# Layer 0 attention rewritten as one stage, with four heads in 32-row groups of TensorE

### Which function is being tuned?

```python
def _L0_attn_ref(x, W_qkv, b_qkv, W_out, b_out):   # x [2, 1024, 128], 16 heads of 8
    qkv = (x @ W_qkv + b_qkv).reshape(B, T, 3, H, Dh).transpose(2, 0, 3, 1, 4)
    q, k, v = (qkv[0], qkv[1], qkv[2])
    ...
    q = q * cos + rotate_half(q) * sin
    k = k * cos + rotate_half(k) * sin
    scale = 1.0 / np.sqrt(Dh)
    attn = jax.nn.softmax(jnp.einsum('bhqd,bhkd->bhqk', q, k) * scale, axis=-1)
    out = jnp.einsum('bhqk,bhkd->bhqd', attn, v)
    out = out.transpose(0, 2, 1, 3).reshape(B, T, C)
    return out @ W_out + b_out
```

### What was edited?

The three stages become one. The queries and keys are projected and rotated as before, but their high and low parts stay in the core's memory. A matmul with a 0/1 matrix ("spread") puts the rows of four heads into four groups of 32 rows: 8 rows each of high, high and low parts for the keys, of high, low and high parts for the queries, and a row for the maximum. A unit is four heads and 512 queries of one sequence (16 units). Its 32 maxima matmuls take 32 rows each, head after head, and go to three single banks in turn; VectorE reduces them. The negated maxima are transposed by TensorE into a spare row of the shifted queries. Scores are made for two heads at a time into a pair of banks, and one exponential takes the pair. The products of the four heads go to four 32-column groups, 512 columns each. The result is transposed once a unit, scaled into the rows of all heads, and the output projection is done once for each 512 tokens over all 128 channels, with the bias, in place of a projection for each head. Below, the load, rotation and value projection are left out of the diff.

```diff
--- before.py
+++ after.py
@@ -2260,7 +2260,6 @@
     with ExitStack() as ctx:
         per = Persistent(nc, ctx)
-        load_stage(nc, per, t["L0_attn_x"], t["ident"])
         parts = [
             lambda: layer0_attention(nc, per, t),
             lambda: layer0_ffn(nc, per, t),
@@ -2277,13 +2276,472 @@
 def layer0_attention(nc, per, t):
-    with ExitStack() as ctx:
-        heads = SmallHeads(nc, Held(nc, ctx, "L0"))
-        small_qkv_stage(nc, per, "L0_qkv", heads, t["L0_attn_W_qkv"], None, t["L0_attn_b_qkv"],
-                        (t["rotation"], t["cos"], t["sin"]))
-        attention_stage(nc, per, "L0_attn", "small", H8, D8, D8 ** -0.5,
-                        t["L0_attn_W_out"].rearrange("(h d) o -> d h o", d=D8), heads=heads)
-    norm_stage(nc, per, "L0_norm0", per.acc, per.x_rows, bias=t["L0_attn_b_out"])
+    UNITS = 16
+    LEAD = 8
+    LAG = 2
+    KEPT = 4
+    SCALE = D8 ** -0.5
+    STEPS = [(0, 0), (0, 1), (1, 0), (1, 1), (0, 2), (0, 3), (1, 2), (1, 3)]
+    def e_order():
+        yield from (("stack", 0, i) for i in range(4))
+        yield "final", 0
+        for u in range(UNITS):
+            for s in range(8):
+                yield from (("exp", u, s, k) for k in range(2))
+                yield from after_step(u, s)
+        yield "cols", 3
+    def after_step(u, s):
+        if u % 2 == 0 and 1 <= s <= 4 and u // 2 + 1 < UNITS // 2:
+            yield "stack", u // 2 + 1, s - 1
+        if s == 6 and u + 1 < UNITS:
+            yield "final", u + 1
+        if s == 5 and u in (9, 11, 15):
+            yield "cols", {9: 0, 11: 1, 15: 2}[u]
+    def maxima_at(u, s):
+        first = 32 * (u + 1) + 4 * s + LEAD
+        return [divmod(n, 32) for n in range(first, first + 4) if n < 32 * UNITS]
+    def m_order():
+        yield from (("max", *divmod(n, 32)) for n in range(32 + LEAD))
+        for u in range(UNITS):
+            for s in range(8):
+                yield from (("max", *n) for n in maxima_at(u, s))
+                if s == 3 and u:
+                    yield "turn", u - 1
+                if s == 6 and u in (9, 11, 15):
+                    yield "rows", {9: 0, 11: 1, 15: 2}[u]
+        yield "turn", UNITS - 1
+        yield "rows", 3
+    e_at = {use: n for n, use in enumerate(e_order())}
+    m_at = {use: n for n, use in enumerate(m_order())}
+    RING = 2
+    M_RING = 3
...
+        values = st.sb("values", [P, TILES, H8, 32])
+        keys = st.sb("keys", [P, 2, SEQ], F32R)
+        queries = st.sb("queries", [P, 2, SEQ], F32R)
+        shifted = st.sb("shifted", [P, 2, HALF], F32R)
+        probs = st.sb("probs", [P, KEPT * 4, HALF])
+        part_max = st.sb("part_max", [P, 2, 4, 4, 2])
+        neg_max = st.sb("neg_max", [P, 2, 4, P], F32R)
+        out_cols = st.sb("out_cols", [P, 2, HALF])
+        recip = st.sb("recip", [P, 2, 16])
+        o_cols = st.sb("o_cols", [P, 2, HALF])
+        ps = st.ps("ps", [P, 8, HALF])
...
+        def e_bank(n):
+            return ps[:, 3 + 2 * (n % RING), :]
+        def m_banks(n):
+            return ps[:, n % M_RING, :]
+        outs = ps[:, 7, :]
...
+            def stack(Q, i):
+                b, g = divmod(Q, 4)
+                n = e_at["stack", Q, i]
+                rows, cols = slice(32 * g, 32 * g + 32), slice(b * SEQ + (i % 2) * HALF, b * SEQ + (i % 2 + 1) * HALF)
+                x = "kq"[i // 2]
+                pe.wait_ge(low_ready, STEPS.index((i // 2, 2 * b + i % 2)) + 1)
+                at_least(pe, e_drained, n - RING + 1)
+                hi, lo = (2, 3) if x == "k" else (0, 1)
+                nc.tensor.matmul(e_bank(n), spread[rows, hi, :], parts[x + "h"][rows, cols], start=True, stop=False)
+                nc.tensor.matmul(e_bank(n), spread[rows, lo, :], parts[x + "l"][rows, cols],
+                                 start=False, stop=True).then_inc(e_filled, 1)
+            def final(u):
+                b, g, half = parts_of(u)
+                n = e_at["final", u]
+                rows = slice(32 * g, 32 * g + 32)
+                cols = slice(b * SEQ + half * HALF, b * SEQ + (half + 1) * HALF)
+                at_least(pe, e_drained, n - RING + 1)
+                nc.tensor.matmul(e_bank(n), spread[rows, 0, :], parts["qh"][rows, cols], start=True, stop=False)
+                nc.tensor.matmul(e_bank(n), spread[rows, 1, :], parts["ql"][rows, cols], start=False, stop=False)
+                pe.wait_ge(max_joined, u + 1)
+                for j in range(4):
+                    last = nc.tensor.matmul(ps[:, 3 + 2 * (n % RING), j * P:(j + 1) * P], neg_max[:, u % 2, j, :], ident_r[:, :],
+                                            start=False, stop=j == 3)
+                last.then_inc(e_filled, 1)
+            def maximum(u, j):
+                b, g, half = parts_of(u)
+                q, part, h = j // 8, (j // 4) % 2, j % 4
+                n = m_at["max", u, j]
+                if j == 0 and half == 0:
+                    pe.wait_ge(e_drained, e_at["stack", u // 2, 3] + 1)
+                at_least(pe, m_drained, n - M_RING + 1)
+                rows = slice(32 * h, 32 * h + 32)
+                nc.tensor.matmul(m_banks(n), queries[rows, (u // 2) % 2, half * HALF + q * P:half * HALF + (q + 1) * P],
+                                 keys[rows, (u // 2) % 2, part * HALF:(part + 1) * HALF],
+                                 start=True, stop=True).then_inc(m_filled, 1)
+            def scores(u, s, k):
+                n = e_at["exp", u, s, k]
+                if s == 0 and k == 0:
+                    pe.wait_ge(e_drained, e_at["final", u] + 1)
+                at_least(pe, e_drained, n - RING + 1)
+                for h in (2 * k, 2 * k + 1):
+                    rows = slice(32 * h, 32 * h + 32)
+                    last = nc.tensor.matmul(ps[:, 3 + 2 * (n % RING) + h % 2, :], keys[rows, (u // 2) % 2, s * P:(s + 1) * P],
+                                            shifted[rows, u % 2, :], start=True, stop=True)
+                last.then_inc(e_filled, 1)
+            def products(u, s):
+                b, g, half = parts_of(u)
+                if s == 0:
+                    at_least(pe, out_saved, u)
+                pe.wait_ge(e_drained, e_at["exp", u, s, 1] + 1)
+                for h in range(4):
+                    last = nc.tensor.matmul(outs[32 * h:32 * h + 32, :], values[:, b * QB + s, 4 * g + h, :],
+                                            probs[:, (s % KEPT) * 4 + h, :], start=s == 0, stop=s == 7,
+                                            skip_group_check=True)
+                last.then_inc(values_done, 1)
+            def turn(u):
+                n = m_at["turn", u]
+                pe.wait_ge(out_saved, u + 1)
+                at_least(pe, m_drained, n - M_RING + 1)
+                for j in range(4):
+                    last = nc.tensor.transpose(m_banks(n)[:, j * P:(j + 1) * P], out_cols[:, u % 2, j * P:(j + 1) * P],
+                                               per.ident[:, :])
+                last.then_inc(m_filled, 1)
...
+            pe.wait_ge(sin_done, 8)
+            pe.wait_ge(spread_ready, 2)
+            pe.wait_ge(v_copied, CHUNKS)
+            for i in range(4):
+                stack(0, i)
+            for n in range(32 + LEAD):
+                maximum(*divmod(n, 32))
+            final(0)
+            for u in range(UNITS):
+                for s in range(8):
+                    ahead = maxima_at(u, s)
+                    scores(u, s, 0)
+                    for j in ahead[0:2]:
+                        maximum(*j)
+                    scores(u, s, 1)
+                    for j in ahead[2:4]:
+                        maximum(*j)
+                    if s >= LAG:
+                        products(u, s - LAG)
+                    elif u:
+                        products(u - 1, s + 8 - LAG)
+                    for use in after_step(u, s):
+                        if use[0] == "stack":
+                            stack(*use[1:])
+                        elif use[0] == "final":
+                            final(u + 1)
+                        else:
+                            to_cols(use[1])
+                    if s == 3 and u:
+                        turn(u - 1)
+                    if s == 6 and u in (9, 11, 15):
+                        to_rows({9: 0, 11: 1, 15: 2}[u])
+            for s in range(8 - LAG, 8):
+                products(UNITS - 1, s)
+            turn(UNITS - 1)
+            to_cols(3)
+            to_rows(3)
...
+            def save(u):
+                act.wait_ge(values_done, 8 * (u + 1))
+                at_least(act, m_filled, m_at["turn", u - 2] + 1 if u >= 2 else 0)
+                nc.scalar.activation(out_cols[:, u % 2, :], outs, ACT.Copy).then_inc(out_saved, 1)
...
+            for n, use in enumerate(e_order()):
+                act.wait_ge(e_filled, n + 1)
+                if use[0] == "stack":
+                    Q, i = use[1:]
+                    cols = slice((i % 2) * HALF, (i % 2 + 1) * HALF)
```

(71 more changed lines are left out.)

184 lines of the change are left out of this document (added).

### What does the profiler show before the change?

The page is one execution under the profiler, slowest core; times in us unless marked ns, Lnnn a source line. Parts: engine busy times, 40 slices in busy tenths (PEclk is TensorE's granted clock), DMA queues, the critical chain, the costliest instruction groups (busy, mean ns, idle before and its releaser), DMA issues. The chain is left out here.

```text
span 3587.1 us, 48335 instructions
## 1 busy us (share of the span) xinstructions
PE 3118.0 (87%) x14997; PEld 1764.4 (49%) x14997; DVE 1824.6 (51%) x4001; ACT 1239.1 (35%) x1974; POOL 1104.5 (31%) x686
## 2 busy tenths in 40 slices
PE   5999999999758997462899994969999999999797
PEld 3344444444336665361455553855555555555444
DVE  4455555555426654323565645555666666666311
ACT  1233333333206664120333431314444444444331
POOL 2000000000014443223466661015555555555400
PEclk6576666666657768695899996979999999999898
DMA  4000000000031001271000000000000000000100
GB/s 133 18 24 18 19 22 18 18 24 18 7 105 40 27 24 40 64 216 46 4 1 2 2 1 15 23 13 3 2 2 1 2 1 2 1 2 1 34 0 12
DMA packets 83610, 90.11 MB, mean 25 GB/s; under 512 B 21069, under 2 KB 64407, under 8 KB 83527
## 3 DMA queue, kind: packets, MB, share of 16 engines
q1 hardware_dynamic: 67478, 66.83, 6.3%
q0 software_dynamic: 4528, 10.70, 1.1%
q10 hardware_dynamic: 11520, 11.54, 1.0%
HBM read 63.22 MB, written 25.17 MB: 25 GB/s over the span
## 5 line engine op out<-in xcount | busy, mean ns | idle before, releaser
L960 DVE TENSOR_REDUCE L_attn_part_max<-L_attn_work 128x1 f32<-128x512 f32 x1280 | 874.0, 691 | 490.9 <-PE L_attn_work L721 486.2
L906 ACT ACTIVATE L_attn_probs<-L_attn_scores 128x1024 f32<-128x1024 f32 x640 | 655.2, 1024 | 1217.5 <-PE L_attn_scores L741 621.0
L680 POOL TENSOR_TENSOR L_attn_prob_sum<-L_attn_prob_sum,L_attn_probs 128x1024 f32<-128x1024 f32 x288 | 683.7, 2374 | 267.2 <-ACT L_attn_probs L906 263.1
L738 PE MATMUL L_attn_scores<-L_attn_queries,L_attn_keys 128*128 128x512 f32 (+1 forms) x1280 | 657.1, 527 | 8.4 <-DMA L_attn_queries_b<-L_attn_max_rows 5.8
L758 PE MATMUL L_attn_outs<-L_attn_probs,L_attn_values 128*32 128x256 f32 (+1 forms) x3584 | 639.2, 564 | 0.0
L738 PEld LDWEIGHTS L_attn_scores<-L_attn_queries,L_attn_keys 128*128 128x128 f32 (+1 forms) x1280 | 263.9, 213 | 259.6 <-issue 165.9
L721 PE MATMUL L_attn_work<-L_attn_keys,L_attn_queries 128*128 128x512 f32 x768 | 347.1, 455 | 39.4 <-DVE L_attn_queries L954 26.7
L205 POOL MEMSET L_norm_power<- 128x16 f32 x8 | 0.9, 114 | 1187.6 <-POOLq L80 1175.7
L721 PE MATMUL L_attn_work<-L_attn_keys_m,L_attn_queries_m 64*128 64x512 f32 x512 | 339.8, 669 | 16.1 <-DVE L_attn_queries L998 10.2
L741 PE MATMUL L_attn_scores<-L_attn_queries_b,L_attn_keys_b 65*128 65x512 f32 x768 | 306.8, 399 | 0.0
L721 PEld LDWEIGHTS L_attn_work<-L_attn_keys,L_attn_queries 128*128 128x128 f32 x768 | 147.4, 192 | 292.4 <-DVE L_attn_part_max L960 202.0
(11 more groups left out here) (284 smaller groups left out, 3747.7 us busy)
## 6 DMA issues: line engine op xcount, KB each, us to landing
L_attn_keys<-L_stack_k SPq DMA_DIRECT2D x64, 128.0 KB, 2.4
L_attn_queries<-L_stack_q SPq DMA_DIRECT2D x64, 128.0 KB, 2.5
L_experts_up<-L_ffn_routed_gate_w SPq DMA_DIRECT2D x48, 128.0 KB, 2.2
L_experts_up<-L_ffn_routed_up_w SPq DMA_DIRECT2D x48, 128.0 KB, 2.4
L_experts_down<-L_ffn_routed_down_w SPq DMA_DIRECT2D x48, 128.0 KB, 2.5
L_stack_q<-L_qkv_qh SPq DMA_DIRECT2D x16, 256.0 KB, 5.1
L_stack_q<-L_qkv_ql ACTq DMA_DIRECT2D x16, 256.0 KB, 5.1
L_attn_keys_m<-L_stack_k SPq DMA_DIRECT2D x32, 128.0 KB, 2.4
```

Source lines behind the costliest of these rows:

```text
L680: nc.gpsimd.tensor_tensor(prob_sum[b][:, :], probs[:, 0, :] if k == 1 else prob_sum[b][:, :], probs[:, k, :], ALU.add).then_inc(probs_adde ...
L738: last = nc.tensor.matmul(scores[:, bank, cols], keys[b][:, k * P:(k + 1) * P], queries[b][:, cols], start=True, stop=small)
L906: nc.scalar.activation(probs[:, k, :], scores[:, k % 2, :], ACT.Exp, scale=scale).then_inc(exp_done, 1)
L960: nc.vector.tensor_reduce(part_max[:, k // 2, k % 2:k % 2 + 1], work[:, bank, :], AX.X, ALU.max).then_inc(work_drained, 1)
```

### What were the times without the change?

| what | value |
|---|---|
| median of 3 executions | 3589.4 us (3585.94 to 3597.04) |
| span of the profiled execution | 3587.1 us |
| first transpose of the norm behind layer 0's attention | at 974.7 us |
| TensorE busy | 3118.0 us (87%) |
| VectorE busy | 1824.6 us (51%) |
| ScalarE busy | 1239.1 us (35%) |
| GpSimd busy | 1104.5 us (31%) |

### What did the forecast say?

TensorE was taken to bound layer 0's attention. 85 us to the loop, 576 us of loop and 15 us of tail replace 975 us with 676 us; 7 us less for the bias, some lost to start-up: 3290 us, range 3120 to 3460 us.

### Did it help?

Run time went down by 7.5%.

The new kernel takes 3314.6 us (median of 4 runs, 3309.9 to 3321.0) where the kernel before took 3587.7 us beside it: a ratio of 0.9249, 95% interval 0.9217 to 0.9281, 273 us less. The profiled execution has a span of 3319.1 us. A granted clock of 1.0 is the level of 2.4 GHz, one of 0.5 that of 1.2 GHz, and a value between is a mixture of stretches at both.

What follows compares the result with a forecast made beforehand.

Steps and rivals of the forecast that it cites:

- TensorE bounds the stage, and stays the bound: Layer 0's attention, 200 to 400 us: TensorE busy all 200 us at clock 0.68, VectorE 110 us, ScalarE 69 us.
- the floor of 24 us a unit: New loop: ScalarE's 16 exponentials and VectorE's 32 reduces, 22 us, form the floor, about 24 us a unit.
- The stage from 975 to 676 us: Layer 0's attention: 85 us to the loop, 576 us of loop, 15 us of tail; 300 us less.
- the unit: Four heads, 512 queries: 45 us if row groups run one after another, 36 us with overlap in pairs and some waiting.
- the start: Before the new loop: load and projections, then 40 maxima ahead with 28 us of reduces; 85 us in all.
- the tail: After the new loop, before the next stage: 15 us.
- 7 us for the bias: Norm behind the attention: 7 us less again, as it no longer adds a bias.
- The price of a matmul, and the overlap in pairs: Loop step: two scores 0.71 us, eight products 1.08 us, 5.6 us a step; 4.2 us if 32-row groups overlap in pairs.
- The clock: New loop on TensorE: 0.68 before; 32-row matmuls pulling it to 0.5 was part of the way to a slower kernel.
- Some waiting: New loop: allowance beyond the 4.2 us step with paired overlap, giving 36 us a unit.
- The head projections, 6.6 us a unit, 106 us in all: Layer 0's attention: removing stacking through DRAM and head projections takes away 106 us, 6.6 us a unit.
- The way to a loss: New loop: no row-group overlap and clock 0.5 give 61 us a unit, loop 980 us, kernel 3690 us; slower 0.07.

### Why the prediction held, and where its steps were off

The prediction was 3290 us with a range of 3120 to 3460 us; 3314.6 us were measured.

The main cause of the gain is that TensorE, which bounds layer 0's attention, is held for much less time by the same scores and maxima. What becomes a unit (four heads, 512 queries) took it 53.4 us before and takes 37.6 us now; over the 16 units that is 252 of the 268 us between the two profiled executions. At the same clock of 0.5, eight of these matmuls and their products take 7.5 us before (eight at 0.69 us, the mean of the nine between 408.78 and 416.00 us without the products, and 2.0 us of products), 5.6 us in the new kernel with all matmuls in one row group, and 4.6 us in the new kernel as it is. Two things make the difference:

- The overlap of heads in different 32-row groups. With all matmuls in one row group the new kernel took 3454.7 us, so the overlap is worth about 145 us, give or take 34 us (111 us in the profiled stages). It is the largest part that was shown by itself.
- The end of the alternation and of the head projections. Some 120 us of the gain stayed without the overlap. The old kernel alternated between matmuls of 64 and of 65 rows, the new one has one form for both. What this is worth inside the new kernel was not measured alone; it is bounded by those 120 us, of which the projections of each head, now gone, are some 70 us (estimate from a run with five of eight left out), and the clock, lower in the new kernel, takes some away.

That the alternation is costly was shown in the old kernel. Making both matmuls 65 rows, by one row of zeros, took it to a ratio of 0.9159 (3278 us), below the new kernel; making both 64 rows, which also leaves the maximum out of the exponential, took it to 0.9244 (3312 us). These gains are not the alternation's share in the change: they hold a rise of the clock (from 0.67 to 1.00 with 65 rows) that the new kernel did not get. Its clock in the same stretch was 0.60.

- **TensorE bounds the stage, and stays the bound**: right in the main. VectorE and ScalarE were waiting for it in both traces, and the floor of 24 us a unit was not reached. But TensorE itself now stood idle for 34 of 300 us, mostly for a bank that VectorE had still to reduce.
- **The stage from 975 to 676 us**: the unit was put at 36 us and took 37.6 us; the start was put at 85 us and took 93 us, the tail at 15 us and took 22 us. The stage ended at 717 us, 48 us behind the 669 us of the prediction (676 us less 7 us for the bias). The rest of the kernel was 10 us shorter in the trace, and the prediction had kept back 9 us; so the profiled execution came out 29 us behind 3290 us and the median 25 us.
- **The price of a matmul, and the overlap in pairs**: these were off, and the errors cancelled, which was luck. The prediction took 0.355 us for a matmul and 1.08 us for eight products. The first is a price at the clock of 1.0, of two scores in a row (0.66 us from start to next start, at 435.51 us of the old trace); the second is one at 0.5 (1.01 us; 0.57 us at 1.0). So the sum mixed two clocks. At 0.5 a matmul of the one form cost 0.43 to 0.51 us without overlap, which made a step longer than forecast. But four row groups overlap, not two: four scores hold the engine for 0.59 us at 0.5 and 0.34 us at 1.0, which made it shorter. The unit without overlap was put at 45 us and took 44.5 us, at a clock of 0.58 where 0.68 had been assumed.
- **The alternation**: not seen, though it costs 0.29 us at a time at the clock of 0.5 and 0.20 us at 1.0. The new unit's sum did not need it. But the prediction's own prices give some 51.6 us for the old unit (45 us, and 6.6 us of projections) where it counted 54 us, and this gap was passed over. Its 54 us in turn came from 865 us for the loop; from the first score to the last it was 854 us.
- **The clock**: the prediction had named a lower clock only as the way to a loss. It came, from 0.67 to 0.60 in 200 to 500 us. With 128 rows in place of 32 for the same instructions, and no overlap, the new kernel took 3171.4 us at a clock of 0.98, against 3454.7 us at 0.58 with one 32-row group.
- **"Some waiting"**: there was a wait of 0.77 us a step for one of three banks; putting the products before the fourth maximum took some 56 us off (3264.4 us).
- **The head projections, 6.6 us a unit, 106 us in all**: too high. Leaving out five of eight in the old kernel brought 42 us, so about 70 us for all (estimate).
- **The way to a loss**: no overlap and a clock of 0.5 were put at 61 us a unit and 3690 us. Without overlap the new kernel stayed 120 us below the old one, at a clock of 0.58. Even at 0.5 eight steps of 5.57 us are 44.6 us, or near 50 us with the 0.6 us a step that the prediction adds for the rest (estimate), so 61 us was too much: part of the prices scaled up by it were prices at 0.5 already.

The Trainium skill, "TensorEngine Tiling (Array Packing)", section Key Properties, says that changing the tiling mode, and not just the tile, drains TensorE. The traces agree, if 64 and 65 rows count as two modes: a form after another form cost 0.72 us, after the same form 0.43 us, at the clock of 0.5, and 65 rows for both took the same time as 128. The Trainium skill, "TensorE: Matmul & The Clock Gate", Part 3, gives a speedup of 3.07 for four row tiles of 32 rows and 512 columns. Here four in one group cost about 1.7 us at 0.5 and four in four groups 0.59 us, 2.9 times.

### What carries over to other kernels?

Look for matmuls of slightly different row counts that alternate, such as 64 and 65: give both the same form, if need be with a row of zeros, before rewriting anything; here that one row was worth more than the new stage. Read a matmul's price from start to next start, at both clocks and in the order in which the loop has it, not from one convenient pair, and do not add a price at one clock to a price at the other. Small row groups overlap, but here they came with a low clock; try the same loop with all rows, zeros in those of the other heads (for the new kernel that was timed, without the zeros, but not made to work). Place independent work between the last two uses of a short ring of banks.

### What did the runs show of the hardware that was not expected?

- The granted clock of a loop in which TensorE is busy for 299 of 300 us was 0.58 with 32-row matmuls and 0.98 with 128-row ones, the products of 128 rows between them staying as they were. With 64 and 65 rows alternating it was 0.67, with 65 or 128 for both 1.00.
- In the old kernel the clock of 1.0 came and went with the form. It rose at about 394 us, in the stretch where head projections (128 rows) and scores (65 rows) follow each other without a 64-row matmul, and was back at 0.5 at 402 us, after maxima of 64 rows had come between the scores again. It rose in the same way behind the projections of 421 and 445 us and was back at 0.5 at 439 us for the first of them. This was seen, not tested.
- The price of a change of form is about that of one weight load. At 0.5 it is 0.29 us (0.72 less 0.43 us) and the load of a score takes 0.29 us, starting together with its matmul (413.11 us); at 1.0 it is 0.20 us and the load takes 0.18 to 0.19 us.
- A weight load can be hidden under a running matmul of the same rows: with all matmuls on rows 0 to 31 two of them cost 0.86 us at 0.5, 0.43 us each. With 64 rows for both in the old kernel the load starts at 323.52 us, under the matmul of 323.35 us.
- One and the same loop, with 64 rows for both, ran at 0.5 for some 440 us and then at 1.00. Why it rose then, and what about alternating forms or 32-row groups holds the clock down, stays open.
